# Sixteen groups of four chunks, part of the weight split on GpSimd, and a second layer that takes two chunks at once

### What is the reference?

```python
# B=2048 users, L=200 behaviours, 2D=128 features; H1=80, H2=40
q = jnp.broadcast_to(queries[:, None, :], (B, L, twoD))
feats = jnp.concatenate([q, user_behaviors, q - user_behaviors, q * user_behaviors], axis=-1)
h = jax.nn.sigmoid(jnp.einsum('blf,fh->blh', feats, w1) + b1)
h = jax.nn.sigmoid(jnp.einsum('blh,hk->blk', h, w2) + b2)
scores = jnp.einsum('blk,ko->blo', h, w3) + b3
scores = jnp.where((masks != 0)[:, :, None], scores, NEG_LARGE)
attn = jax.nn.softmax(scores, axis=1)
return jnp.sum(attn * user_behaviors, axis=1)
```

### What was edited?

Groups are now four chunks each, 16 of them, and two bursts belong to each. The second layer takes two chunks in one matmul of 400 columns, the two halves of the hidden units in two steps; `t1` gets four buffers for it. The last two operations of the split (`part2`, `parts`) go to GpSimd, ahead of every fourth chunk of `wx` from the 11th on. The order of a group's work by step stands in `PLAN`: `b` and `B` a burst (`B`: widened behind the scores), `f` the top, `s` the split, `X` and `x` the exponential ahead of or behind the step's tanhs. The table ends four steps after the last chunk, instead of six. The last couple of chunks and the last burst use banks that are free by then. Masks are laid out as 16 groups of 200 columns instead of nine, and are turned into penalties at steps 5, 20 and 44.

The diff, without the layout of constants on the host:

```diff
 WBUF = 4
...
 BATCH = 4
-MASK_PIECES = ((0, 2), (2, 5), (5, GROUPS))
-MASK_AT_STEP = (4, 17, 41)
+GROUPS = CHUNKS // BATCH
+MASK_PIECES = ((0, 4), (4, 10), (10, GROUPS))
+MASK_AT_STEP = (5, 20, 44)
 MASK_AFTER = (4, 8, 12)
 PARTS = 3
-PART_ROWS = 8
+PART_ROWS = CHUNK
...
+T1BUF = 4
+SCORE_LAG = BATCH + 2
 PARTS_BUF = 3
+SPLIT_LAG = 11
 def tile_of(j, p):
...
     return tile_of(j, len(PIECES))
...
+PLAN = ('', '', '', '', '', '', 'f', 'Xs', '', 'b', 'f', 'Xsb', '', 'b', 'f', 'Xsb', '', 'b', 'f', 'Xsb', '', 'b', 'f', 'Xsb', '', 'b', 'f', 'Xsb', '', 'b', 'f', 'Xsb', '', 'b', 'f', 'Xsb', '', 'b', 'f', 'Xsb', '', 'b', 'f', 'Xsb', '', 'b', 'f', 'Xsb', '', 'b', 'f', 'Xsb', '', 'b', 'f', 'Xsb', '', 'b', 'f', 'Xsb', '', 'b', 'f', 'Xsb', 'fB', 'Xsb', 'b', 'b')
+STEPS = len(PLAN)
+assert sum(p.lower().count("b") for p in PLAN) * BURST == USERS
+assert all("".join(PLAN).lower().count(c) == GROUPS for c in "fxs")
+def counted(step, what):
+    return sum(p.lower().count(what) for p in PLAN[:step])
+LAST_COUPLE = CHUNKS // 2 - 1
+BURSTS = USERS // BURST
 def users_of(burst, tile):
...
+    g, pair = divmod(burst, CHUNK // PAIR)
+    return [(g * BATCH + tile) * CHUNK + PAIR * pair + m for m in range(PAIR)]
+def second_at(step):
+    couple, part = divmod(step - 2, 2)
+    if step == CHUNKS:
+        return [(couple, 0), (couple, 1)]
+    return [(couple, part)] if 2 <= step < CHUNKS else []
+def scores_at(step):
+    if step == CHUNKS:
+        return GROUPS - 1
+    g, left = divmod(step - SCORE_LAG, BATCH)
+    return g if left == 0 and 0 <= g < GROUPS - 1 else None
...
+        def z2_of(couple, m):
+            return z1_ps[m] if couple == LAST_COUPLE else z2_ps
+        def wide_of(q):
+            return (z1_ps[1], z2_ps, z1_ps[0], bank[7]) if q == BURSTS - 1 else wide_ps
         e = bank[7][:, L:2 * L]
         in_early, in_later = sem("in_early"), sem("in_later")
...
         @block.gpsimd
         def _(pool):
+            def split_weights(g):
+                pool.wait_ge(rest_done, g + 1)
+                nc.gpsimd.tensor_scalar(part2[:, :], rest[:, :], taken_off[1], None, ALU.mult).then_inc(part2_done, 1)
+                pool.wait_ge(part2_done, g + 1)
+                if g >= PARTS_BUF:
+                    pool.wait_ge(wide_mm, (g - PARTS_BUF + 1) * BATCH * CHUNK // BURST)
+                nc.gpsimd.tensor_tensor(parts[:, g % PARTS_BUF, :], rest[:, :], part2[:, :], ALU.subtract).then_inc(parts_done, 1)
             pool.wait_ge(in_early, 16)
             for i in range(1, CHUNKS):
+                g, left = divmod(i - SPLIT_LAG, BATCH)
+                if left == 0 and g >= 0:
+                    split_weights(g)
                 q_i = q_all[:, i * CHUNK:(i + 1) * CHUNK]
                 if i >= 3:
...
                 nc.gpsimd.tensor_tensor(wx[:, i % WBUF, :, :], wx_raw[:, i % 2, :, :],
                                         w_xbc[:, :].rearrange("p (a h) -> p a h", a=1).broadcast_to([128, CHUNK, H1]),
                                         ALU.add).then_inc(wx_ready, 1)
+            for g in range((CHUNKS - 1 - SPLIT_LAG) // BATCH + 1, GROUPS):
+                split_weights(g)
         @block.scalar
         def _(act):
...
             act.wait_ge(warmed, 1)
             act.wait_ge(bias1_set, CHUNK)
...
+            def second_tanh(couple, m):
+                g, at = divmod(2 * couple, BATCH)
+                act.wait_ge(z2_mm, 2 * couple + m + 1)
+                if at == 0 and m == 0 and g >= 2:
                     act.wait_ge(score_mm, g - 1)
-                nc.scalar.activation(t2[:, g % 2, k % BATCH, :], z2_ps[:, 0:2 * L], ACT.Tanh,
+                nc.scalar.activation(t2[:, g % 2, m, at:at + 2, :].rearrange("p a l -> p (a l)"), z2_of(couple, m)[:, 0:2 * L], ACT.Tanh,
                                      scale=0.25).then_inc(t2_done, 1)
+            def exponentials(g):
+                act.wait_ge(top_done, g + 1)
+                if g >= 1:
+                    act.wait_ge(rest_done, g)
+                nc.scalar.activation(e[:, :], masked[:, :], ACT.Exp, bias=top[:, :], scale=-1.0,
+                                     accum_out=e_sum[:, :]).then_inc(e_done, 1)
             for i in range(STEPS):
+                if "X" in PLAN[i]:
+                    exponentials(counted(i, "x"))
                 if i < CHUNKS:
                     for n in range(2):
                         act.wait_ge(z1_mm, 2 * i + n + 1)
-                        if n == 0 and i >= 2:
-                            act.wait_ge(z2_mm, i - 1)
+                        if n == 0 and i >= T1BUF:
+                            act.wait_ge(z2_mm, 2 * ((i - T1BUF) // 2 + 1))
                         for m in range(PAIR):
                             j = PAIR * n + m
-                            last = nc.scalar.activation(t1[:, i % 2, j, :], z1_ps[n][:, m * L:(m + 1) * L],
+                            last = nc.scalar.activation(t1[:, i % T1BUF, j, :], z1_ps[n][:, m * L:(m + 1) * L],
                                                         ACT.Tanh, bias=bias1[:, j, i:i + 1], scale=0.5)
                         last.then_inc(t1_done, 1)
...
+                for couple, m in second_at(i):
+                    second_tanh(couple, m)
+                if "x" in PLAN[i]:
+                    exponentials(counted(i, "x"))
         @block.vector
         def _(dve):
...
             def find_top(g):
-                dve.wait_ge(score_mm, (FIRST[g] + SIZES[g]) // BATCH)
+                dve.wait_ge(score_mm, g + 1)
                 dve.wait_ge(penalty_set, max(p for p in range(len(MASK_PIECES)) if MASK_PIECES[p][0] <= g) + 1)
                 if g >= 1:
...
                 dve.wait_ge(recip_done, g + 1)
                 nc.vector.tensor_scalar(part1[:, :], e[:, :], e_recip[:, :], taken_off[0], ALU.mult, ALU.mult).then_inc(part1_done, 1)
                 dve.wait_ge(part1_done, g + 1)
+                if g >= 1:
+                    dve.wait_ge(parts_done, g)
                 nc.vector.scalar_tensor_tensor(rest[:, :], e[:, :], e_recip[:, :], part1[:, :],
                                                ALU.mult, ALU.subtract).then_inc(rest_done, 1)
...
             def pool_burst(q):
                 dve.wait_ge(wide_mm, q + 1)
                 for c in range(TILES):
                     for m, u in enumerate(users_of(q, c)):
-                        nc.vector.scalar_tensor_tensor(x_of(u), x_of(u), 1.0, wide_ps[c][:, m * L:(m + 1) * L],
+                        nc.vector.scalar_tensor_tensor(x_of(u), x_of(u), 1.0, wide_of(q)[c][:, m * L:(m + 1) * L],
                                                        ALU.mult, ALU.mult,
                                                        accum_out=pooled_sb[:, u:u + 1]).then_inc(pooled, 1)
             for i in range(STEPS):
                 if i in MASK_AT_STEP:
                     set_penalty(MASK_AT_STEP.index(i))
...
+                q, f, g = counted(i, "b"), counted(i, "f"), counted(i, "s")
+                for what in PLAN[i]:
+                    if what in "bB":
+                        pool_burst(q)
+                        q += 1
+                    elif what == "f":
+                        find_top(f)
+                    elif what == "s":
+                        split_weights(g)
         @block.tensor
         def _(pe):
...
                     if m == PAIR - 1:
                         last.then_inc(z1_mm, 1)
-            def second_layer(k):
-                pe.wait_ge(t1_done, 2 * (k + 1))
-                if k == 0:
+            def second_layer(couple, m):
+                k = 2 * couple
+                cols = (TILE, REST + 1)[m]
+                if m == 0:
+                    pe.wait_ge(t1_done, 2 * (k + 2))
+                if couple == 0 and m == 0:
                     pe.wait_ge(bias1_set, CHUNK)
                     pe.wait_ge(w2_set, CHUNK)
...
+                elif couple != LAST_COUPLE:
+                    pe.wait_ge(t2_done, 2 * couple + m)
+                for j in range(CHUNK):
+                    last = nc.tensor.matmul(z2_of(couple, m)[TILE * j:TILE * j + cols, 0:2 * L].rearrange("p (a l) -> p a l", a=2),
+                                            w2_all[:, j, m * TILE:m * TILE + cols], t1[:, k % T1BUF:k % T1BUF + 2, j, :],
+                                            start=True, stop=True)
                 last.then_inc(z2_mm, 1)
...
+            def scores(g):
+                pe.wait_ge(t2_done, BATCH * (g + 1))
+                if g == 0:
                     pe.wait_ge(w3_set, 2)
-                if half == 0 and g >= 1:
+                else:
                     pe.wait_ge(rest_done, g)
                 for m in range(2):
                     for c in range(TILES):
-                        last = nc.tensor.matmul(score_ps[TILE * c:TILE * (c + 1), 0:L], w3_pick[:, half, m, :],
-                                                t2[:, b % 2, c, m * L:(m + 1) * L],
```

(82 more changed lines are left out.)

### What did one profiled run look like?

The page is one execution under the profiler, slowest core; times in us unless marked ns, Lnnn a source line. Parts: engine busy times, 40 slices in busy tenths (PEclk is TensorE's granted clock), DMA queues, the critical chain, the costliest instruction groups (busy, mean ns, idle before and its releaser), DMA issues.

```text
span 173.3 us, 7837 instructions; the slowest of 8 cores (170.6 to 173.3 us)
## 1 busy us (share of the span) xinstructions
PE 146.3 (84%) x3152; PEld 99.4 (57%) x3152; DVE 106.6 (61%) x602; ACT 122.2 (70%) x340; POOL 99.3 (57%) x130
## 2 busy tenths in 40 slices
PE   7685998999999989998999899989998999661120
PEld 3473875787566756675667566666666666420000
DVE  3851055505655685568556875685568556888865
ACT  3085897798878878887888788887989698711000
POOL 0899765685867666767777767675767550000000
PEclk9999999999999999999999999999999999975555
DMA  5999859666756665666666656675666600000000
GB/s 157 262 304 306 269 160 319 186 172 182 240 177 180 189 193 171 183 187 198 168 189 194 204 176 187 198 201 175 186 185 194 201 18 4 0 4 0 2 28 2
DMA packets 10260, 28.38 MB, mean 164 GB/s; under 512 B 1264, under 2 KB 1520, under 8 KB 10224
## 3 DMA queue, kind: packets, MB, share of 16 engines
q1 hardware_dynamic: 10224, 27.88, 55.1%
HBM read 27.74 MB, written 0.13 MB: 161 GB/s over the span
## 4 chain that ended last, share of the span: by engine, by line
PE 62%; DVE 26%; issue 5%; DMA 4%; ACT 1%; SPq 1%; ACTq 0%; DVEq 0%
PE bank L416 29%; PE bank L432 22%; DVE xs L378 16%; PE bank L448 6%; PE bank L467 5%; DMA xs<-in_xT 4%; DVE part L366 2%; DVE part L361 2%; DVE rest L363 2%; DVE parts L371 1%; DVE masked L353 1%; ACT bank L304 1%; DVE e_recip L359 1%; SPq L233 0%; SPq L225 0%
## 5 line engine op out<-in xcount | busy, mean ns | idle before, releaser
L293 ACT ACTIVATE t<-bank,bias 128x200 f32<-128x200 f32 x256 | 88.5, 428 | 16.0 <-DVE bias L324 6.1
L378 DVE SCALAR_TENSOR_TENSOR xs<-xs,bank 128x200 f32<-128x200 f32 x256 | 75.0, 358 | 35.5 <-PE bank L467 35.5
L416 PE MATMUL bank<-xs,wx 128*32 128x200 f32 (+1 forms) x1536 | 83.9, 334 | 1.9 <-DMA xs<-in_xT 0.9
L264 POOL TENSOR_TENSOR wx<-wx_raw,w_xbc 128x320 f32<-128x320 f32 x63 | 55.6, 882 | 37.8 <-PE bank L416 36.9
L416 PEld LDWEIGHTS bank<-xs,wx 128*32 128x32 f32 (+1 forms) x1536 | 53.9, 105 | 20.3 <-issue 5.1
L432 PE MATMUL bank<-t,w_all 128*32 128x200 f32 (+1 forms) x1024 | 59.0, 336 | 2.1 <-issue 2.1
L254 POOL TENSOR_TENSOR wx_raw<-early_sb 128x320 f32<-128x320 f32 x63 | 46.2, 733 | 4.2 <-DMA early_sb<-in_early 4.2
L281 ACT ACTIVATE t<-bank 128x400 f32<-128x400 f32 x64 | 32.9, 515 | 11.5 <-PE bank L432 10.9
L432 PEld LDWEIGHTS bank<-t,w_all 128*32 128x32 f32 (+1 forms) x1024 | 30.9, 99 | 14.1 <-issue 7.3
L467 PE MATMUL bank<-parts,user_sel 32*128 32x200 bf16 x256 | 12.1, 265 | 16.6 <-DVE xs L378 16.6
L378 DVE DVE_READ_ACCUMULATOR xs<-xs,bank 128x1 f32 x256 | 21.1, 82 | 0.0
(11 more groups left out here) (30 smaller groups left out, 21.4 us busy)
## 6 DMA issues: line engine op xcount, KB each, us to landing
xs<-in_xT SPq DMA_DIRECT2D x64, 400.0 KB, 4.3
valid_i<-in_masks SPq DMA_DIRECT2D x1, 400.0 KB, 6.6
later_sb<-in_later SPq DMA_DIRECT2D x1, 302.5 KB, 5.7
valid_i<-in_masks SPq DMA_DIRECT2D x1, 300.0 KB, 7.1
early_sb<-in_early SPq DMA_DIRECT2D x1, 290.0 KB, 3.8
valid_i<-in_masks SPq DMA_DIRECT2D x1, 200.0 KB, 10.0
out<-pooled_sb SPq DMA_DIRECT2D x1, 120.0 KB, 1.7
out<-pooled_sb SPq DMA_DIRECT2D x1, 8.0 KB, 1.4
```

The costliest lines, as they stand in the source:

```text
L264: nc.gpsimd.tensor_tensor(wx[:, i % WBUF, :, :], wx_raw[:, i % 2, :, :], w_xbc[:, :].rearrange("p (a h) -> p a h", a=1).broadcast_to([128, ...
L293: last = nc.scalar.activation(t1[:, i % 2, j, :], z1_ps[n][:, m * L:(m + 1) * L], ACT.Tanh, bias=bias1[:, j, i:i + 1], scale=0.5)
L378: nc.vector.scalar_tensor_tensor(x_of(u), x_of(u), 1.0, wide_ps[c][:, m * L:(m + 1) * L], ALU.mult, ALU.mult, accum_out=pooled_sb[:, u:u + ...
L416: last = nc.tensor.matmul(z1_ps[n][at:at + units, m * L:(m + 1) * L], wx[:, i % WBUF, j, h:h + units], x_of(i * CHUNK + j), start=True, st ...
```

### How long did it take before?

| | before |
|---|---|
| time, median of 3 (range) | 176.5 us (176.38 to 177.35) |
| the profiled execution: time / span of its slowest core | 175.12 us / 173.3 us |
| spans of the 8 cores | 170.6 to 173.3 us |
| TensorE busy | 146.3 us (84%) |
| ScalarE busy | 122.2 us (70%) |
| VectorE busy | 106.6 us (61%) |
| GpSimd busy | 99.3 us (57%) |
| DMA queue of the loads | 27.88 MB, 55.1% of 16 engines' span |

### What was predicted before the run?

The prediction took TensorE to set the steady pace and VectorE's chain to set the tail. From 176.5 us it took 7 for the tail and added 1.5 for late bursts: 171.0 us, range 167.5 to 174.5.

### What happened to the run time?

Faster: a run takes 6.7% less time than it did.

The changed kernel takes 165.01 us (median of 4, 164.51 to 165.34) against 176.93 us for the one before (median of 4, 176.38 to 177.40): the ratio is 0.933, with a 95% interval of 0.928 to 0.938. Some executions of these kernels are several us longer, with some of their cores at a lower granted clock; the times of the experiments leave them out.

A forecast was written before the change was run, and what follows sets the result against it.

The forecast's parts named there:

- The tail, forecast 7 us less: After the last first layer: VectorE's chain sets the time and falls from 22.5 to about 15.5 us.
- the forecast order: Tail after last scores: top 0.4, burst 2.4, first part of split 1.2, burst 2.4, widening 0.7, two bursts 4.7 us.
- The steady stage, forecast 1 to 2 us more: Steady stage, paced by TensorE: VectorE's tighter cycle makes some bursts late, costing 1 to 2 us over the kernel.
- I expect some late bursts to hold TensorE: Steady stage: bursts late on VectorE make TensorE wait, 1 to 2 us over the kernel, 1.5 in the sum.
- a chain of two chunks in 4.1 us: Steady stage: TensorE's chain for two chunks, nearly all matmuls, taken as the pace; four steps are 8.2 us.
- VectorE's cycle of 7.2 to 7.7 us: Steady stage: VectorE's bursts, top, exponential, waits and split work in four steps, set against 8.2 us; penalty steps extra.
- The strongest counter-case, 177.5 us: Steady stage: VectorE's cycle exceeds 8.2 us, 14 groups each hold TensorE 0.6 us, some 8 us; slower had chance 0.10.
- The change doesn't remove columns there: Steady second layer: half as many matmuls, each twice as wide; may save part of 0.14 us behind a widening.
- GpSimd, forecast 3 us more in 20: Steady stage: GpSimd, busy about 14 of 20 us, has room for two 200-column operations per four steps, about 3 more.

### Why the prediction had the sign right and the size wrong

**The main cause, as measured.** Two things shorten the kernel by 11.9 us, 176.93 to 165.01. Groups of four leave less for the end: the tail, counted from the 60th of the second layer's 64 tanhs to the end, falls from 29.6 to 23.1 us, and small groups alone bring it to 24.1. And the pace falls from 2.23 to 2.137 us a chunk, in the main because VectorE no longer holds TensorE; that is the work of the last two operations of the split, moved from VectorE to GpSimd. The five holds of 0.53 to 0.56 us between 60 and 140 us are 2.7 of the pace's 4.1 us. With the move alone on the kernel before, the pace was 2.167 us, which is 2.8 us less over 44 chunks, and the time 171.36 us, 0.967 of before. With the move alone undone in the changed kernel, the pace was 2.291 us and the time 172.41 us, 0.983 of before (0.933 with it). Of the other 1.4 us of the pace, 0.6 are the second layer's taking two chunks at once, as the run without that shows; the last 0.8 wasn't separated. The two parts need one another: small groups without the move run at 2.29 to 2.31 us a chunk.

**The tail, forecast 7 us less (about 15.5 us behind the last first layer, against 22.5).** Right in its order and nearly in its sum. The last first layer ends at about 145.8 us after the change and the last burst at 161.57, 15.8 us. By the count from the 60th tanh it is 6.5 us shorter. Each step of the forecast order (top, burst over the exponential, half a split, burst, widening, two bursts together) stands in the chain, within 0.15 us of its forecast. Two small misses cancel in part: from the last first layer to the end of the last scores it took 4.4 us where 3.6 were forecast, and the steps behind took 11.3 where 11.8 were. The free banks for the last burst are 0.8 us of the tail: with the last burst in the same banks as the others it was that much longer.

**The steady stage, forecast 1 to 2 us more.** This is the step that failed: "I expect some late bursts to hold TensorE", put at +1.5 us in the sum. Between 20 and 147 us TensorE didn't wait for VectorE once on the slowest core, and the stage got 4.1 us shorter over 44 chunks. That is 5.6 us of the 6.0 between 171.0 and 165.01. Two readings went wrong. The pace was taken from a chain of two chunks in 4.1 us. That stretch holds neither the scores (0.68 us once in four chunks) nor a hold: eight chunks took 17.8 us, so four took 8.9 and not 8.2. So VectorE's cycle of 7.2 to 7.7 us was set against a limit that was too low. And the holds that were there (0.53 to 0.56 us, once in each eight chunks) were not priced as something that the change could remove, though the sum over TensorE's waits named VectorE with 11 of them (six in the tail), and moving about 1 us of VectorE's chain was in the diff.

**The strongest counter-case, 177.5 us, with the exponential behind ScalarE's tanhs and 0.6 us of hold in each group.** It saw a part of the ring, which goes from one burst through TensorE's widening and matmuls, ScalarE's exponential and VectorE's split back to a burst. With both operations left on VectorE the ring is real: 9.19 us for four chunks against TensorE's 8.54, which is 0.6 us a group, and 172.41 us in all. What kept the changed kernel from it is 1.04 us: without the two operations the ring is 8.15 us by the same chain, 0.4 us under TensorE's 8.54.

**"The change doesn't remove columns there".** Right. The second layer costs 0.67 to 0.68 us a chunk in either shape, and the 0.79 us behind a widening against 0.82 is nearly all that was won there. With the second layer back to one chunk at a time the pace rose by 0.014 us a chunk, 0.6 us in all, and the time to 167.42 us (0.955 of before, against 0.933). About 1 us stands in the start (45.0 against 44.0 us up to the 16th of the second layer's tanhs), where TensorE stopped on every core for 1.2 to 2.4 us with no releaser in the profile. Why wasn't tested, and the rest of the difference in time is open.

**GpSimd, forecast 3 us more in 20.** Its busy time rose by 21.8 us over the kernel, 0.68 for each of 32 operations, and by 4.1 us in the 20 us from 100 us on (14.33 to 18.43). That is 92% busy there. It has little room left, but on the slowest core no matmul waited for it. The profile puts one wait of a weight load in the tail down to it (3.2 us), but GpSimd was done 0.7 us before the burst that the same widening waited for.

### What carries over to other kernels?

Take the pace of a stage from many repeats of its longest period, here groups of eight chunks and not two, and list what the limiting engine waits for before adding costs of one's own: a small wait that comes back regularly is a gain on offer. Then follow the ring from one late instruction back to itself through all engines, and compare its length with the limiting engine's own work. One microsecond taken from the ring decided here between 2.29 and 2.14 us a chunk, while the busy sums hardly changed. In an engine that works in order, an instruction placed one step too early behind another engine's chain holds everything behind it, here by 2.3 us in each group.

### What did the runs show of the hardware?

The first operation of the moved pair took 0.60 to 0.65 us on VectorE most times while GpSimd was at work, and 0.32 to 0.33 in the tail, when GpSimd had nothing left to do. In the kernel before (start, duration), one with the GpSimd operation that ran when it started, and one from the tail:

```profile
94.51 0.71 POOL L254 TENSOR_TENSOR wx_raw<-early_sb 128x320 f32<-128x320 f32 x1
94.72 0.62 DVE L366 TENSOR_SCALAR part<-rest,later_sb 128x200 bf16<-128x200 f32 x1
148.22 0.33 DVE L366 TENSOR_SCALAR part<-rest,later_sb 128x200 bf16<-128x200 f32 x1
```

The duration follows what was left of the GpSimd operation. Above that was 0.50 us (94.72 to 95.22), and VectorE ended 0.12 us after it. With small groups alone, once only 0.31 us were left (107.99 to 108.30), and the operation was as much shorter:

```profile
107.58 0.72 POOL L254 TENSOR_TENSOR wx_raw<-early_sb 128x320 f32<-128x320 f32 x1
107.99 0.43 DVE L366 TENSOR_SCALAR part<-rest,later_sb 128x200 bf16<-128x200 f32 x1
```

On all cores of three kernels that have it on VectorE (the one before, small groups alone, the changed one with the split undone), it started 250 times with at least 0.2 us left of a GpSimd operation, and ended 0.11 to 0.14 us after that one's end each time. Where no GpSimd operation overlapped it, it took 0.32 or 0.33 us in all 66 cases.

The Trainium skill, "SBUF — State Buffer", section "Who interferes with whom", names `tensor_scalar` among the VectorE operations that can take the port pair shared with GpSimd, and says that whichever engine comes second is fully blocked. These rows agree: VectorE's operation doesn't end until GpSimd's is over. So about 0.3 of the pair's 1.04 us on VectorE was a wait for GpSimd.

On GpSimd the same operation took 785 ns, more than the subtraction of two tensors behind it (572 ns) and more than the product of 320 elements (724 ns). The number of inputs or elements alone doesn't order them:

```profile
L273 POOL TENSOR_TENSOR wx_raw<-early_sb 128x320 f32<-128x320 f32 x63 | 45.6, 724 | 3.6 <-DMA early_sb<-in_early 3.6
L257 POOL TENSOR_SCALAR part<-rest,later_sb 128x200 bf16<-128x200 f32 x16 | 12.6, 785 | 22.0 <-DVE rest L392 21.9
L262 POOL TENSOR_TENSOR parts<-rest,part 128x200 bf16<-128x200 f32 x16 | 9.2, 572 | 1.3
```

So the pair costs about 1.4 us on GpSimd against 1.04 on VectorE, and was still worth moving, since it left the ring.
